# First weight product moved ahead of the graph, counts made stationary, degrees from a column of ones, gate one block later

**Profile.** The page is one execution under the profiler, slowest core; times in us unless marked ns, Lnnn a source line. Parts: engine busy times, 40 slices in busy tenths (PEclk is TensorE's granted clock), DMA queues, the critical chain, the costliest instruction groups (busy, mean ns, idle before and its releaser), DMA issues. The chain is left out here.

```text
span 1236.4 us, 22200 instructions
## 1 busy us (share of the span) xinstructions
PE 993.4 (80%) x8386; PEld 768.4 (62%) x8386; DVE 664.0 (54%) x1663; ACT 397.1 (32%) x767; POOL 271.6 (22%) x283
## 2 busy tenths in 40 slices
PE   4147999999965899999999898868686249999950
PEld 4136999999962444579999554434354137777730
DVE  6896888888830222331000034565556757777736
ACT  0063777777740000002220014323334313333310
POOL 0260000000000000000000012444555546565620
PEclk9997999999997999999999997888877679999985
DMA  7611444444443333356664334344331412222236
GB/s 238 225 71 62 157 158 158 158 159 157 160 146 120 120 120 120 115 168 228 245 245 156 122 121 132 119 142 124 106 97 52 155 53 83 84 84 83 82 115 232
DMA packets 93527, 169.15 MB, mean 137 GB/s; under 512 B 6409, under 2 KB 70673, under 8 KB 93163
## 3 DMA queue, kind: packets, MB, share of 16 engines
q1 hardware_dynamic: 77365, 132.18, 31.0%
q0 software_dynamic: 11104, 30.56, 7.9%
q10 hardware_dynamic: 4950, 4.93, 1.4%
HBM read 103.05 MB, written 67.92 MB: 138 GB/s over the span
## 5 line engine op out<-in xcount | busy, mean ns | idle before, releaser
L922 PE MATMUL ps<-blocks,ef 125*128 125x512 f16 (+2 forms) x1400 | 295.6, 375 | 26.0 <-DMA blocks<-counts_dst_side 25.3
L922 PEld LDWEIGHTS ps<-blocks,ef 125*128 125x128 f16 x1400 | 143.6, 103 | 173.8 <-issue 51.7
L892 PE MATMUL ps<-region 128*125 128x256 f16 x1250 | 166.4, 274 | 0.0
L846 PE MATMUL ps<-region 128*125 128x256 f16 x1250 | 136.6, 273 | 0.0
L846 PEld LDWEIGHTS ps<-region 128*125 128x125 f16 x1250 | 136.5, 137 | 0.1
L599 POOL DMA_DIRECT2D stage<-L_ffn_W x16 | 12.4, 774 | 557.0 <-ACT stage L677 552.8
L892 PEld LDWEIGHTS ps<-region 128*125 128x125 f16 x1250 | 133.9, 138 | 0.0
L656 ACT ACTIVATE region<-ps 128x500 f16<-128x500 f32 (+1 forms) x175 | 95.2, 544 | 116.1 <-PE ps L824 113.0
L824 PE MATMUL ps<-blocks 128*128 128x125 f16 x1250 | 104.6, 225 | 22.5 <-DVE blocks L1129 22.4
L1127 DVE TENSOR_TENSOR blocks<-edge_cols,region 128x1000 f16<-128x1000 f16 (+1 forms) x175 | 109.7, 627 | 21.5 <-PE ps L824 21.4
L1129 DVE TENSOR_TENSOR blocks<-edge_cols,iota_h 128x1024 f16<-128x1024 f16 (+1 forms) x175 | 111.6, 638 | 0.0
(11 more groups left out here) (232 smaller groups left out, 1303.9 us busy)
## 6 DMA issues: line engine op xcount, KB each, us to landing
ounts_src_side_then_rows<-region SPq DMA_DIRECT2D x25, 800.0 KB, 7.8
region<-ounts_src_side_then_rows SPq DMA_DIRECT2D x25, 800.0 KB, 5.5
counts_dst_side<-region SPq DMA_DIRECT2D x25, 781.2 KB
blocks<-counts_dst_side SPq DMA_DIRECT2D x10, 1625.0 KB
blocks<-counts_dst_side SPq DMA_DIRECT2D x10, 1500.0 KB
stage<-L_ffn_W SPq DMA_DIRECT2D x16, 512.0 KB, 4.0
stage<-L_ffn_W POOLq DMA_DIRECT2D x16, 512.0 KB, 5.7
ounts_src_side_then_rows<-region SPq DMA_DIRECT2D x1, 6400.0 KB, 18.7
```

The lines of the kernel that those rows point to most:

```text
L846: ins = e.matmul(ps[0:SROWS, bank, 0:D], counts[:, a, :], feat[:, a, part * D:(part + 1) * D], start=a == 0 and part == 0, stop=a == NT - ...
L892: ins = e.matmul(ps[0:SROWS, 4 + s % 2, 0:D], counts[:, a, :], feat[:, a, part * D:(part + 1) * D], start=a == 0 and part == 0, stop=a == ...
L922: ins = e.matmul(ps[:, 2 * (n % 2) + fb, 0:w], ef[0:SROWS, s, part * D + fb * P:part * D + (fb + 1) * P], blocks[0:SROWS, h % 3, s - s0, 0 ...
```

**Starting point.**

| what | before |
|---|---|
| median of 3 runs | 1238.71 us (1236.38 to 1238.9) |
| the profiled execution's own time | 1238.19 us |
| its span in the profile | 1236.4 us |
| TensorE (PE) busy | 993.4 us, 80% |
| weight loads (PEld) busy | 768.4 us, 62% |
| VectorE (DVE) busy | 664.0 us, 54% |
| ScalarE (ACT) busy | 397.1 us, 32% |
| GpSimd (POOL) busy | 271.6 us, 22% |
| graph, 140 to 350 us: PE, DVE busy | 210.00 us, 175.21 us |
| second product of layer one, 375 to 530 us: PE busy | 138.07 us |
| second product of layer two, 700 to 940 us: PE, DVE, ACT, POOL busy | 191.42, 120.22, 76.95, 101.42 us |

**Reference program.**

```python
def _hypergraph_conv(x, hei, W, b, num_nodes, num_edges):
    src, he = hei[0], hei[1]
    xw = x @ W.T
    deg_n = jax.ops.segment_sum(ones, src, num_segments=num_nodes)
    deg_e = jax.ops.segment_sum(ones, he, num_segments=num_edges)
    d_inv = jnp.where(deg_n > 0, 1.0 / deg_n, 0.0)
    b_inv = jnp.where(deg_e > 0, 1.0 / deg_e, 0.0)
    edge_feat = b_inv[:, None] * jax.ops.segment_sum(xw[src], he, num_segments=num_edges)
    return d_inv[:, None] * jax.ops.segment_sum(edge_feat[he], src, num_segments=num_nodes) + b

g = _layernorm(x)
u = prelu(_hypergraph_conv(g, ..., W1, b1), a)
u = prelu(_hypergraph_conv(u, ..., W2, b2) + g, a)
x = x + u
y = _layernorm(x)
probs = softmax(y @ gate_w + gate_b)          # top 2 of 8 experts
x = x + sum over the two experts of prob * (gelu(y @ W1[e] + b1[e]) @ W2[e] + b2[e])
```

**Modification.** The layer-norm rows are multiplied by the first layer's weights before they meet the graph, six tiles ahead of the first strip and the other nineteen between its quads. The graph's weights are turned ahead of that. `feat` and `ef` get a column of ones beside their high part, so that both products sum the degrees too; the sums of ScalarE's copies, the one-column matmuls and the separate inverse of the source degrees go. Layer one's second product has the counts stationary and `ef` moving, and gives node rows directly. In layer two, the weight product has four slots of PSUM instead of two, the gate of a block runs one block later, and four expert pieces instead of three are split in a block. The block of zeros that clears rows in HBM is 512 instead of 1024 wide.

```diff
 def tensor_program(e):
+            tensor_graph_weights(e)
+            tensor_rows(e, 0, EARLY)            # EARLY = 6
...
             for s in range(NS):
                 if s == 2:
-                    tensor_graph_weights(e)
+                    e.wait_ge(s_quad, 2 * NQ)
+                    e.wait_ge(s_covered, 1)
+                    e.matmul(ps[:, 7, 0:1], ones_f[0:125, :], covered[0:125, 0:1], start=True, stop=True).then_inc(s_covered_sum, 1)
...
+                    if s == 0:
+                        tensor_rows(e, *ROW_SHARES[qi])
...
-            tensor_second_product(e, 0, gw1T)
+            tensor_nodes(e)
...
+        def tensor_rows(e, a0, a1):
+            def product(a):
+                e.wait_ge(s_xcol, a + 1)
...
+                if a >= 2:
+                    e.wait_ge(s_feat, a - 1)
+                for fb in range(FB):
+                    ins = e.matmul(ps[:, 5 + a % 2, 0:D], ycol[:, a % 2, fb * P:(fb + 1) * P], gw1T[:, fb, :], start=fb == 0, stop=fb == FB - 1)
+                ins.then_inc(s_xprod, 1)
+            for a in range(a0, a1):
+                e.wait_ge(s_xn, a + 1)
+                if a >= 1:
+                    e.wait_ge(s_xcol, a)
+                for fb in range(FB):
+                    ins = e.transpose(ps[:, 4, fb * P:(fb + 1) * P], hbuf[:, a % 2, fb * P:(fb + 1) * P], ident_f[:, :])
+                ins.then_inc(s_xturned, 1)
+                if a >= a0 + 1:
+                    product(a - 1)
+            if a1 > a0:
+                product(a1 - 1)
+        def scalar_rows(e, a0, a1):
+            e.wait_ge(s_norm, 1)
+            for a in range(a0, a1):
+                if a >= 2:
+                    e.wait_ge(s_xturned, a - 1)
+                e.activation(hbuf[:, a % 2, :], xt[:, a, :], ACT.Identity, bias=nmr_s[:, a:a + 1], scale=rstd_s[:, a:a + 1]).then_inc(s_xn, 1)
+                e.wait_ge(s_xturned, a + 1)
+                if a >= 2:
+                    e.wait_ge(s_xprod, a - 1)
+                e.activation(ycol[:, a % 2, :], ps[:, 4, 0:D], ACT.Copy).then_inc(s_xcol, 1)
+                if a >= a0 + 1:
+                    scalar_feature(e, a - 1)
+            if a1 > a0:
+                scalar_feature(e, a1 - 1)
+        def scalar_feature(e, a):
+            e.wait_ge(s_xprod, a + 1)
+            e.activation(feat[:, a, 0:D], ps[:, 5 + a % 2, 0:D], ACT.Copy).then_inc(s_feat_high, 1)
+        def vector_rows(e, a0, a1):
+            for a in range(a0, a1):
+                e.wait_ge(s_feat_high, a + 1)
+                e.tensor_tensor(feat[:, a, LOW:LOW + D], ps[:, 5 + a % 2, 0:D], feat[:, a, 0:D], ALU.subtract).then_inc(s_feat, 1)
 def tensor_strip_part(e, s, k):
-                for part in range(2):
-                    ins = e.matmul(ps[0:SROWS, 4 + s % 2, 0:D], counts[:, a, :], feat[:, a, part * D:(part + 1) * D], ...)
+                for at, n in ((0, D + 1), (LOW, D)):
+                    ins = e.matmul(ps[0:SROWS, 4 + s % 2, 0:n], counts[:, a, :], feat[:, a, at:at + n], ...)
...
-                    ins = e.matmul(ps[:, 6, a:a + 1], strips[0:SROWS, 2 + s % 2, a * P:(a + 1) * P], ones_h[0:SROWS, :], ...)
+        def tensor_nodes(e):
...
+            for bi, (b0, bn) in enumerate(BLOCKS):
+                if bi >= 2:
+                    e.wait_ge(s_nodes_out, TILES[bi - 2][1])
+                for hi, (s0, s1) in enumerate(HALVES):
+                    h = bi * 2 + hi
+                    e.wait_ge(s_block[h % 3], 16 * (h // 3 + 1))
+                    for k in range(bn):
+                        for s in range(s0, s1):
+                            for at, n in ((0, D + 1), (LOW, D)):
+                                ins = e.matmul(ps[:, node_bank(b0 + k), 0:n], blocks[0:SROWS, h % 3, s - s0, k * P:(k + 1) * P], ef[0:SROWS, s, at:at + n], ...)
...
 def tensor_second_product(e):        # layer two alone
+                        if s == 2 and bi >= 2:
+                            tensor_logits(e, bi - 2)
                         if s == 4 and bi >= 1:
-                            tensor_weights(e, layer, bi - 1, wT)
-                        if layer == 1:
-                            if s == 9 and bi >= 2:
-                                tensor_ranks(e, bi - 2)
-                            if s == 19 and bi >= 1:
-                                tensor_logits(e, bi - 1)
+                            tensor_weights(e, bi - 1)
+                        if s == 17 and bi >= 2:
+                            tensor_ranks(e, bi - 2)
...
+        def weight_slot(a):
+            k = a - tile_block(a)[0]
+            return ps[:, 4 + k // 2, k % 2 * D:(k % 2 + 1) * D]
 def scalar_program(e):
             for bi in range(NB):
+                if bi >= 2:
+                    scalar_columns(e, bi - 2)
+                    scalar_gate(e, bi - 2)
                 if bi >= 1:
                     scalar_finish(e, bi - 1)
-                    scalar_columns(e, bi - 1)
-                scalar_block(e, 1, bi)
-                if bi >= 1:
-                    scalar_gate(e, bi - 1)
+                scalar_block(e, bi)
 def vector_program(e):
             for bi in range(NB):
+                if bi >= 2:
+                    vector_logits(e, bi - 2, v)
+                    vector_gate(e, bi - 2, v, settle)
                 if bi >= 1:
                     vector_second_layer(e, bi - 1, v, settle)
                 if bi >= 2:
                     vector_places(e, bi - 2, v, settle)
-                if bi >= 1:
-                    vector_logits(e, bi - 1, v)
-                    vector_gate(e, bi - 1, v, settle)
 def scalar_gate(e, bi):  # and pool_split
-            for i in range(3 * bi, min(3 * bi + 3, 2 * NE)):
+            for i in range(4 * bi, min(4 * bi + 4, 2 * NE)):
```

More of the change, by code:

```diff
@@ L109, in gnn_moe_kernel @@
         start_u = sb("start_u", [P, NG // 125], U32)
-        cmax = sb("cmax", [P, CH_ROW], F32)
+        cmax = stT[:, 1, 1, 0:CH_ROW]
         work = sb("work", [P, 4, D], F32)
-        gb1b = work[:, 2, 0:P]
+        gb1b = work[:, 2, :].rearrange("p (b n) -> p b n", b=FB)
         bn6 = sb("bn6", [P, NT, 6], F32)
@@ L308, in gnn_moe_kernel @@
         TILES = [(b0, b0 + bn) for b0, bn in BLOCKS]
+        EARLY = 6
+        ROW_SHARES = [(EARLY + (NT - EARLY) * q // NQ, EARLY + (NT - EARLY) * (q + 1) // NQ) for q in range(NQ)]
         QUAD_BANKS = (0, 1, 7)
@@ L321, in gnn_moe_kernel @@
                              *[(f"{what}_{k}", 1) for k in range(len(TGROUPS)) for what in ("turn", "turned")], ("store_turned", 16), ("p1", 1),
-                             ("degree", 1), ("bound", 1), ("inverse", 1), ("high", 1), ("rest", 1), ("source", 1), ("source_sum", 1)]:
+                             ("degree", 1), ("bound", 1), ("inverse", 1), ("high", 1), ("rest", 1)]:
                 g_at[s, name] = clock
                 clock += by
-        for name in ("source_bound", "source_inverse"):
-            g_at[name] = clock
-            clock += 1
         G_END = clock
@@ L398, in general_tensor @@
                     for part in range(2):
-                        ins = e.matmul(ps[0:SROWS, 7, 0:D], g_src_side[:, a, :], feat[:, a, part * D:(part + 1) * D],
+                        ins = e.matmul(ps[0:SROWS, 7, 0:D], g_src_side[:, a, :], feat[:, a, part * LOW:part * LOW + D],
                                        start=a == 0 and part == 0, stop=a == NT - 1 and part == 1)
[L401 to L404, removed]
                 ins.then_inc(s_general, 1)
@@ L658, in scalar_program @@
                     if s == 0:
-                        for a in range(NT * qi // NQ, NT * (qi + 1) // NQ):
-                            e.wait_ge(s_norm, 1)
-                            e.activation(feat[:, a, 0:D], xt[:, a, :], ACT.Identity, bias=nmr_s[:, a:a + 1], scale=rstd_s[:, a:a + 1]).then_inc(s_feat_high, 1)
+                        scalar_rows(e, *ROW_SHARES[qi])
                     if s >= 1 and qi < len(TGROUPS):
@@ L845, in tensor_program @@
                     for part in range(2):
-                        ins = e.matmul(ps[0:SROWS, bank, 0:D], counts[:, a, :], feat[:, a, part * D:(part + 1) * D],
+                        ins = e.matmul(ps[0:SROWS, bank, 0:D], counts[:, a, :], feat[:, a, part * LOW:part * LOW + D],
                                        start=a == 0 and part == 0, stop=a == NT - 1 and part == 1)
@@ L888, in tensor_strip_part @@
             for a in range(NT * k // NQ, NT * (k + 1) // NQ):
-                if s == 0:
-                    e.wait_ge(s_feat, a + 1)
-                for part in range(2):
-                    ins = e.matmul(ps[0:SROWS, 4 + s % 2, 0:D], counts[:, a, :], feat[:, a, part * D:(part + 1) * D],
-                                   start=a == 0 and part == 0, stop=a == NT - 1 and part == 1)
+                for at, n in ((0, D + 1), (LOW, D)):
+                    ins = e.matmul(ps[0:SROWS, 4 + s % 2, 0:n], counts[:, a, :], feat[:, a, at:at + n],
```

(79 more changed lines are left out.)

177 lines of the change are left out of this document (74 added, 103 removed).

**Effect.** Run time went up by 2.2%.

The kernel after takes 1265.27 us (1265.12 to 1265.91), the kernel before 1237.76 us: a ratio of 1.0224, with a 95% interval of 1.0206 to 1.0241. It is slower by 27.5 us, where 36 us less were forecast. The profiled execution's span is 1263.3 us; it was 1236.4 us.

The account below looks back on a forecast made before the run. The prediction took TensorE to limit the graph stage, busy for all of 140 to 350 us, with VectorE at 175 of 210 us. Its terms, -16 -12 -28 +50 -30 = -36 us, gave 1203 us, range 1168 to 1235 us.

Parts of the forecast that it names:

- the price of the chain: First strip: 25 row tiles at 2.7 to 3.9 us each stretch it from 25 to 60 to 80 us; +50 us.
- six rows free in the wait for the gather: Ahead of the strips: six of 25 row tiles may hide in the gather wait; nineteen stretch the first strip.
- a chain at the slow clock throughout: Strongest way to slower: row chain 80 us more, no gain in layer two, 1263 us; slower given 0.11.
- Layer one's second product: Layer one: weight products, 24.2 us and 5.2 us of waits, leave TensorE's second product; -28 us.
- the one-column sums: Graph strips: 625 one-column matmuls for source degrees, 22.8 us busy but overlapped, go; -16 us.
- the weights' preparation: Between second and third strip: it held TensorE from 97.9 to 111.6 us and moves ahead of the graph; -12 us.
- VectorE's load: Graph stage: VectorE, busy 175 of 210 us, comes near to limiting, so the one-column gain is only 16 us.
- Layer two: Second layer's blocks: 5 us less a block, 30 us in all, less certain as four weight pieces can hold ScalarE.
- a free product bank: Layer two: TensorE waited 4.98 us for it in each block; part of the grounds for -30 us.
- the exponential: Layer two: it no longer stands behind copies of the next block's sums; part of the grounds for -30 us.
- the wait at the turns: Layer two: TensorE waited 2.56 us there in each block; part of the grounds for -30 us.

**Why the prediction was wrong.**

**The main cause.** The kernel became slower because the first layer's weight product, moved ahead of the graph, runs as a chain of 25 rows that hand over between ScalarE and TensorE one at a time: 3.36 us a row, at half of TensorE's clock (1.91 us for a product that takes about 1 us at the full clock). The stretch ahead of the codes became 21.2 us longer and the first strip 59.1 us, 80 us in all, against 57 us that the rest of the change gained. With the turn and the product left out, and the rest of the change in place, the kernel took 1207.2 us, 58 us less. Some 21 of the 80 us remained without turn and product (6.9 us ahead of the codes, where the weights' preparation now stands, and 14 us in the first strip, where rows and quads still take turns). That the chain's form is the cause, and not the work in it, is shown: with the same work, but norms three rows ahead and turns two ahead, a row took 1.19 us, the first strip 40.1 us instead of 84.5 us at a granted clock of 0.95 instead of 0.55, and the whole kernel 1209.2 us, faster than before by 2.3%.

**The step that failed: the price of the chain.** The prediction put 50 us on it: 2.7 to 3.9 us a row, six rows free in the wait for the gather, and 60 to 80 us for the first strip. The row was right (3.36 us). The six rows weren't free: VectorE had waited only 4.11 us for the gather, and the weights' preparation with six rows in a line held its decoding of the codes back by 21 us, from 46.97 to 68.30 us. And the first strip took 84.5 us: 19 rows are 64 us, and the other 21 us are the changes between rows and quads, since VectorE makes the next one-hots only behind the last row's rest. So the term came to 80 us. These 30 us are about half of the 63 us between forecast and result; 20 us are of layer one's second product, and 6 and 3 us of the strips and of layer two.

The prediction had named a chain at the slow clock throughout as its way to a slower kernel, with 80 us for it and 1263 us for the kernel, as the less likely case. The 80 us were right; that the sum came within 3 us of the measured time is luck, as this case had the full 28 us of gain in layer one's second product (8 us measured) and none in layer two (27 us measured).

**Layer one's second product: -28 us forecast, -8 us measured.** The weight products came off TensorE as forecast, but the stage had a second limit just beneath, which the prediction didn't price. The counts are 20 MB (25 strips of 125 rows of 3200 half-precision numbers), and they come at 120 GB/s: 167 us, where TensorE was busy for 162 us before. So the blocks ended last: TensorE waited 38.4 us for them, 23.0 us of it at the start. With 64% of the bytes for the same number of products the stage took another 24 us less, and only the first wait was left. A second queue for the loads left the rate at 120 GB/s and made the kernel 11 us slower.

What holds these loads at 120 GB/s can be narrowed down from the records of single packets in the trace of the kernel after. From 450 to 560 us the packets have 1,024 bytes and take 46 ns, and from five to eight packets of all kinds are in flight at any time, just five for 60% of it. Five times 1,024 bytes in 46 ns are 111 GB/s, close to the rate measured. The next stage, whose loads move 205 GB/s in the mean while TensorE sets the pace, also has packets of 1,024 bytes; they take 51 ns in the mean, and often 16 to 18 of them are in flight at once. So what goes with the 120 GB/s is that some five packets run at a time, and not the length of the rows alone. The block loads cover 125 partitions, the counts and weights that the next stage loads 128; whether that makes the difference wasn't tried.

**The strips: -28 us forecast (16 for the one-column sums, 12 for the weights' preparation), -22 us measured.** The preparation was sized about right: the strip that it had interrupted became 13 us shorter. The sums gave 9 us, not 16. The degrees now come at the end of a strip's first product, and VectorE waits 1.90 us for them in each strip before it can go on with the next one-hots; a strip fell from 10.44 to 10.17 us only. Read two quads later, the strip took 9.92 us, 6 us less in all, in a kernel that took 8 us less. The prediction had reckoned with VectorE's load, not with a new wait.

**Layer two: -30 us forecast, -26.8 us measured.** The size was nearly right, and the mechanism in part. Blocks fell from about 44.7 us to about 39.7 us, one to 43.2 us. The waits that the prediction named went: TensorE's for a free product bank (4.9 to 6.8 us in a block before) and VectorE's for the exponential (7 to 9 us in a block before). But the wait at the turns, which it also named, grew from 2.0 to 3.2 us to 4.5 to 6.1 us, and 14.4 us once. VectorE now waits 7.9 to 15.2 us in four blocks (2.3 to 2.7 us before) for a residual row, whose norm stands behind the four weight pieces on ScalarE, while ScalarE waits up to 7.99 us for a piece. That this is what limits these blocks was read from the trace and not tried.

**What to carry to other kernels.**

Work that is moved off a busy stage must be priced as the chain that it becomes: write down one round with its handovers, at the slow clock as well as the full one if TensorE waits in each round, and prefetch until one engine runs through. A product taken out of a stage gains only down to the stage's next limit, so compare the engine's busy time with the transfer's time (bytes by the rate that the trace shows for this very transfer) before forecasting. A value taken from a later place, as the degrees here, can cost the lookahead of the engine that reads it, even where it saves work.

**What the runs showed that was not expected.**

The clock in the records and the length of the matmuls don't agree early in the kernel after. The windows of that kernel show a granted clock of 1.00 for the rows ahead of the strips, while the product takes 1.91 us there, as it does in the first strip at 0.55:

```profile
49.90:68.00 18.10, 13.68 (x34) 8.82 (x34) 2.16 (x6) 6.19 (x16) 0.00 (x0) 1.00 0.95 331
```

With two queues for layer one's loads the same rows have products of 1.03 us, also at a recorded 1.00. In the first 68 us the length of a known matmul was the better measure of the clock.

The first strip took 39.5 us with no product in it and 40.1 us with all of it pipelined: nearly all the row work on TensorE then runs inside time that the order of rows and quads on VectorE and ScalarE takes anyway.
